# Softmax sums taken from the exp's accumulator on ScalarE to a multiply-and-add pass on VectorE, in a sliding-window attention layer with an RWKV-style FFN

## Chip, cores and metric

One Trainium2 chip, all 8 cores, no traffic between them. The metric is the device time in microseconds of the slowest core. Each core computes one half (2048 rows) of one of four sequences, with its own halo of the neighbouring half, from the raw fp32 inputs.

## The reference

Input x is (4, 4096, 1024) fp32. Layer norm has no gain or bias.

```python
q = (x @ Wq + bq)          # 16 heads of 64
k = (x @ Wk + bk)          # 2 key/value heads of 64, each shared by 8 query heads
v = (x @ Wv + bv)
# each query sees 256 keys: from 128 ahead of it to 127 behind it
scores = jnp.einsum('bgrsd,bgswd->bgrsw', qg, k_win)
probs = jax.nn.softmax(scores, axis=-1)
out = jnp.einsum('bgrsw,bgswd->bgrsd', probs, v_win)
y = layernorm(x + out @ Wo + bo)
# FFN on y, with y_prev the row before
xr = mu_r * y + (1 - mu_r) * y_prev
xk = mu_k * y + (1 - mu_k) * y_prev
r = sigmoid(xr @ W_r.T)
ffn = r * (square(relu(xk @ W_k.T)) @ W_v.T)
result = layernorm(y + ffn)
```

## The kernel before

The program has three phases, each a block of its own, with a barrier between them. All matmuls are bf16 with fp32 sums. Every engine has a queue that it works off in order; the queues are filled by the Python loops, so the order in which functions are emitted is the order of work, and semaphores (the `Chan` objects, named bQK, bEX and so on) tie the queues together.

Phase A projects q, k and v for 2560 rows. It is not touched, nor is phase C, the FFN.

Phase B is the attention: 17 tiles (`tau`) of 128 query rows, each against a band of 384 keys, 16 heads per tile. For each head h of tile tau:

- score (L484, L490): a mask matmul (identity times the band mask) and the score matmul go into one of three PSUM buffers `psc`. A buffer may be overwritten when the exp three heads back is done (bEX).
- exp (L502, function `fex`): ScalarE writes exp(score - 20) as bf16 into `p16`, and with `accum_out` the row's sum into `sall[:, h]`. In the trace this is an ACTIVATE and an ACTIVATION_READ_ACCUMULATOR.
- reciprocal (L515, `frc`): VectorE, one for heads 0 to 7 and one for 8 to 15 of a tile, into `rall`; waits for the exps of its half.
- scale (L529, `fsc`): VectorE, `p16n` = `p16` times `rall`.
- transpose (L551, `ftr`): one DMA transpose for each pair of heads, issued by SyncE when both scales are done, into `pt16`, which holds four pairs.
- AV (L570, L575, `fav2`): six matmuls for a pair of heads, from `pt16` and the transposed values, into the single PSUM buffer `po`.
- cast (L590, `fpo`): VectorE, twice a tile, after pairs 3 and 7, from `po` to `ao16`.
- projection (L607, L611, `fwo`): TensorE, 18 matmuls of 512 columns into `pwo`, once a tile.
- layer norm: z (L622) and its square (L629) on VectorE with accumulators, small statistics, Ln and Exp on ScalarE (L650, L652), and the final write (L659, L672) on VectorE.

A software pipeline lies over this. While the scores and exps of tile tau are made, the scales, transposes and AVs of tile tau-1 (`prev`) run, and the layer norm of tile tau-2 (`prevprev`). The loop over the eight pairs i writes it out by hand: TensorE gets the scores of pair i and, from i = 1 on, the AV of pair i-1 of the tile before; ScalarE the two exps; VectorE the two scales of pair i-1. The layer norm is emitted at i = 3, the reciprocal of the first half at i = 4, and after the loop come pair 7 of the tile before, the second reciprocal and the projection of the tile before.

```python
def emit_stage2(src_st, i):
    sch.emit("vector", src_st["scale"][2 * i])
    sch.emit("vector", src_st["scale"][2 * i + 1])
    sch.emit("sync", src_st["tpe"][i])
    sch.emit("tensor", src_st["avpe"][i])
```

The 8 MB of fp32 weights for the projection and the FFN are loaded from GpSimd's queue at the start of phase B.

Of the kernel before, what the change touches and what calls it, by code (L numbers as in the profile page):

```python
# [8 lines left out]
BF16 = mybir.dt.bfloat16  # L9
bf16 = ml_dtypes.bfloat16  # L10
AF = mybir.ActivationFunctionType
ALU = mybir.AluOpType
# [11 lines left out]
WIN = 384  # L24
# [73 lines left out]
def build_nc(phases=3, astage=9):  # L98
    nc = bass.Bass("TRN2", target_bir_lowering=False)
# [45 lines left out]
    konst = st.enter_context(nc.sbuf_tensor("konst", [128, 8], F32))  # L145
# [10 lines left out]
    with (  # L156
# [22 lines left out]
        sch = Sched()  # L179
# [235 lines left out]
    with (  # L415
# [4 lines left out]
        nc.sbuf_tensor("x32", [128, 2, D], F32) as x32,  # L420
        nc.sbuf_tensor("z32", [128, D], F32) as z32,
        nc.sbuf_tensor("sqd", [128, D], F32) as sqd,
        nc.sbuf_tensor("sall", [128, 16], F32) as sall,
        nc.sbuf_tensor("rall", [128, 2, 16], F32) as rall,
        nc.sbuf_tensor("lnt", [128, 8], F32) as lnt,
# [3 lines left out]
        ExitStack() as bst,  # L429
    ):  # L430
        bQK = Chan(nc, bst, "bQK")
        trs = [Chan(nc, bst, "bTR%d" % i) for i in range(4)]
        bEX = Chan(nc, bst, "bEX")
        bRC = Chan(nc, bst, "bRC")
# [13 lines left out]
        sch = Sched()  # L448
# [8 lines left out]
        prev = None  # L457
        prevprev = None
        for tau in range(NTAU):
            st_ = {"qkpe": [], "exp": [], "scale": [], "tpe": [], "evac": [],  # L460
                   "avpe": [], "po": [], "tail": Sched(), "rc": None, "fx": None}
            vx32 = dX32.post(16)
            def fx(e, tau=tau, vx32=vx32):
                e.wait_ge(dX32.sem, vx32 - 16)
# [7 lines left out]
            for h in range(HEADS):  # L472
                H = 16 * tau + h
                g = h // 8
                ch = h % 8
                hb = 64 * g
                vqk = bQK.post()
                if h % 2 == 0:
                    def fmk2(e, tau=tau, H=H):
                        for dh in range(2):  # L480
                            HH = H + dh
                            if HH >= 3:
                                e.wait_ge(bEX.sem, HH - 2)
                            e.matmul(psc[:, HH % 3, 0:WIN], ident[:, :], maskq[:, :],  # L484
                                     start=True, stop=False)
                    st_["qkpe"].append(fmk2)
                qb = 64 * (h % 2)
                ksrc = k16 if ((h % 2 == 0) == (g == 0)) else k16b
                def fqk(e, tau=tau, h=h, g=g, qb=qb, ksrc=ksrc, H=H):
                    e.matmul(psc[:, H % 3, 0:WIN],  # L490
                             qy[qb:qb + 64, tau, h // 2, :],
                             ksrc[qb:qb + 64, 1 + 128 * tau:1 + 128 * tau + WIN],
                             start=False, stop=True).then_inc(bQK.sem, 1)
                st_["qkpe"].append(fqk)
                vex = bEX.post()
                def fex(e, tau=tau, h=h, H=H, vqk=vqk):
                    e.wait_ge(bQK.sem, vqk)
                    if tau >= 2:
                        e.wait_ge(bSC.sem, 16 * (tau - 2) + h + 1)
                    if tau >= 1:  # L500
                        e.wait_ge(bRC.sem, 2 * (tau - 1) + h // 8 + 1)
                    e.activation(p16[:, tau % 2, h, :], psc[:, H % 3, 0:WIN], AF.Exp,  # L502
                                 bias=konst[:, 0:1],
                                 accum_out=sall[:, h:h + 1]).then_inc(bEX.sem, 1)
                st_["exp"].append(fex)

            rcs = []
            for half in range(2):
                need_ex = 16 * tau + 8 * (half + 1)
                vrc = bRC.post()  # L510
                def frc(e, tau=tau, half=half, need_ex=need_ex):
                    e.wait_ge(bEX.sem, need_ex)
                    if tau >= 2:
                        e.wait_ge(bSC.sem, 16 * (tau - 1))
                    e.reciprocal(rall[:, tau % 2, 8 * half:8 * half + 8],  # L515
                                 sall[:, 8 * half:8 * half + 8]).then_inc(bRC.sem, 1)
                rcs.append(frc)
            st_["rc"] = rcs

            for h in range(HEADS):  # L520
                H = 16 * tau + h
# [12 lines left out]
            for h in range(1, HEADS, 2):  # L534
                H = 16 * tau + h
# [58 lines left out]
            tail = st_["tail"]  # L594
# [86 lines left out]
# [5 lines that stand above are left out]
                for hh, fp in src_st["po"]:  # L686
                    if hh == 2 * i + 1:
                        sch.emit("vector", fp)

            for i in range(8):  # L690
                if i == 3 and prevprev is not None:
                    sch.extend(prevprev["ln"])
                sch.emit("tensor", pq[3 * i])
                sch.emit("tensor", pq[3 * i + 1])
                sch.emit("tensor", pq[3 * i + 2])
                sch.emit("scalar", st_["exp"][2 * i])
                sch.emit("scalar", st_["exp"][2 * i + 1])
                if prev is not None and i >= 1:
                    emit_stage2(prev, i - 1)
                if i == 4:  # L700
                    sch.emit("vector", st_["rc"][0])
# [45 lines left out]
    with (  # L747
# [37 lines left out]
        sch = Sched()  # L785
# [6 lines left out]
        for G in range(NFG):  # L792
            head = Sched()
            tail = Sched()
# [231 lines left out]
def _get_nc():  # L1026
    global _NC_CACHE
    if _NC_CACHE is None:
        _NC_CACHE = build_nc()
    return _NC_CACHE  # L1030
# [62 lines left out]
```

## Time and profile before

| | us |
|---|---|
| median of 2 runs (1094.68 to 1103.86) | 1099.27 |
| the profiled execution | 1100.81 |
| its span, first to last instruction, on the slowest core (core 6) | 1099.3 |
| spans of the eight cores | 1084.8 to 1099.3 |
| TensorE busy / VectorE busy / ScalarE busy | 585.4 / 308.9 / 263.8 |
| first scale of phase B to the z of its last tile | 204.1 to 745.6 |

A span is the time on one core; the time of the run is a little more. Busy time counts the instructions of an engine; the rest is waiting. The attention phase has a pattern that repeats once a tile, so one tile of the timeline, read engine by engine, says what the phase is waiting for. Times in the timeline are microseconds from the start of the span.

### The profile page before, as it was taken

What the parts mean: (1) busy time and instruction counts of PE and PEld (TensorE: products, weight loads), DVE (VectorE), ACT (ScalarE), POOL (GpSimd) and SP (SyncE); (2) the same over time, 40 slices, a digit from 0 to 9 for tenths busy, and PEclk for the clock granted to TensorE, in tenths of its full rate; (3) what the DMA queues carried; (4) which work ended last, traced back from release to release, by engine and by line L of the source; (5) the groups of instructions that cost most, each with busy time, mean ns of one, the idle gap of its engine ahead of it and who ended that gap; (6) DMA issues with size and microseconds to landing.
All of it is one profiled execution on the core that took longest, in us unless ns stands there. A gap on an engine that the chain in (4) does not pass through costs nothing. (4 is left out here: it accounts for less than half of the span.)

```text
span 1099.3 us, 11424 instructions; the slowest of 8 cores (1084.8 to 1099.3 us)
## 1 busy us (share of the span) xinstructions
PE 585.4 (53%) x2796; PEld 225.5 (21%) x2834; DVE 308.9 (28%) x767; ACT 263.8 (24%) x720; POOL 54.8 (5%) x69
## 2 busy tenths in 40 slices
PE   0067665315666556566566655541681781681582
PEld 0022222002222112122222221110330330230231
DVE  0022212003232232332232323234226226216304
ACT  0011101313322333333333233300122122122122
POOL 2000001000000000000000000000020020030030
PEclk9998877556666666666666666665796796786687
DMA  9844432993333333333423233322301201201001
GB/s 124 134 91 74 79 63 44 165 189 82 77 59 76 78 64 76 68 61 74 78 64 76 58 78 71 69 58 48 49 13 64 49 14 64 48 1 77 1 1 77
DMA packets 178142, 75.05 MB, mean 68 GB/s; under 512 B 165920, under 2 KB 166048, under 8 KB 178080
## 3 DMA queue, kind: packets, MB, share of 16 engines
q1 hardware_dynamic: 165248, 48.37, 22.1%
q0 software_dynamic: 12832, 25.96, 12.6%
q8 instruction: 26, 0.43, 0.2%
q14 instruction: 36, 0.29, 0.1%
HBM read 43.01 MB, written 8.39 MB: 47 GB/s over the span
## 5 line engine op out<-in xcount | busy, mean ns | idle before, releaser
L502 ACT ACTIVATE p<-psc,konst 128x384 bf16<-128x384 f32 x272 | 155.6, 577 | 348.0 <-PE psc L490 336.8
L570 PE MATMUL po<-pt,vt 128*64 128x128 bf16 x408 | 63.5, 289 | 181.1 <-DMA pt<-p16n 180.8
L862 PE MATMUL pr<-w16r,xr 128*128 128x512 bf16 x251 | 64.0, 418 | 131.2 <-DVE xk L841 130.8
L484 PE MATMUL psc<-maskq,ident 128*128 128x384 bf16 x272 | 106.2, 427 | 35.3 <-ACT p L502 30.3
L607 PE MATMUL pwo<-w16o,ao 128*128 128x512 bf16 x255 | 93.2, 528 | 28.9 <-DVE ao L590 28.9
L590 DVE CAST ao<-po 128x512 bf16<-128x512 f32 x34 | 23.5, 692 | 240.6 <-PE po L575 240.6
L570 PEld LDWEIGHTS po<-pt,vt 128*64 128x64 bf16 x408 | 36.0, 141 | 216.8 <-issue 216.8
L925 PE MATMUL pr<-w16vf,kact 128*128 128x512 bf16 x250 | 65.0, 421 | 19.6 <-POOL kact L906 13.2
L296 PE MATMUL paP<-xfm,w16k 128*128 128x512 bf16 x40 | 17.5, 618 | 95.1 <-DMA xfm<-x16t 95.1
L529 DVE TENSOR_SCALAR p16n<-p,rall 128x384 bf16<-128x384 bf16 x272 | 65.4, 311 | 0.1
L575 PE MATMUL po<-pt,vt 128*64 128x128 bf16 x408 | 64.9, 292 | 0.0
L366 PE MATMUL paP<-xfm,w16q 128*128 128x512 bf16 (+1 forms) x315 | 60.8, 347 | 3.8 <-DVE k16b L328 3.0
L862 PEld LDWEIGHTS pr<-w16r,xr 128*128 128x128 bf16 x256 | 26.7, 106 | 168.3 <-issue 143.8
L490 PE MATMUL psc<-k,qy 64*128 64x384 bf16 x136 | 58.3, 428 | 0.0
L490 PE MATMUL psc<-k16b,qy 64*128 64x384 bf16 x136 | 58.2, 428 | 0.0
L939 DVE TENSOR_TENSOR g<-pr,r 128x1024 f32<-128x1024 f32 x16 | 19.5, 1220 | 131.4 <-PE pr L925 131.4
L887 PE MATMUL pk<-xk,w16kf 128*128 128x512 bf16 x252 | 56.1, 379 | 0.2
L382 ACT ACTIVATE qy<-paP,bq_s 128x512 bf16<-128x512 f32 (+1 forms) x20 | 12.5, 624 | 172.7 <-PE paP L366 169.9
L502 ACT ACTIVATION_READ_ACCUMULATOR p<-psc,konst 128x1 f32 x272 | 53.3, 196 | 0.0
L906 POOL TENSOR_TENSOR kact<-krelu 128x512 bf16<-128x512 bf16 x32 | 33.3, 1041 | 335.1 <-ACT krelu L898 335.1
L622 DVE SCALAR_TENSOR_TENSOR z<-pwo,x 128x1024 f32<-128x1024 f32 x17 | 20.8, 1224 | 101.6 <-PE pwo L611 101.6
L874 ACT ACTIVATE r<-pr 128x1024 bf16<-128x1024 f32 x16 | 16.4, 1025 | 129.5 <-PE pr L862 129.5
(68 smaller groups left out, 524.0 us busy)
## 6 DMA issues: line engine op xcount, KB each, us to landing
x<-xpad POOLq DMA_DIRECT2D x17, 512.0 KB, 3.8
out<-out SPq DMA_DIRECT2D x16, 512.0 KB, 2.6
x16t<-xpad POOLq DMA_DIRECT2D x5, 1024.0 KB, 9.6
pt<-p16n SPq DMA_TRANSPOSE x136, 2.8
w16q<-wq POOLq DMA_DIRECT2D x1, 2048.0 KB, 29.7
w16o<-wo POOLq DMA_DIRECT2D x1, 2048.0 KB, 18.6
w16r<-wr POOLq DMA_DIRECT2D x1, 2048.0 KB, 30.5
w16kf<-wkf POOLq DMA_DIRECT2D x1, 2048.0 KB, 42.6
```

Source lines behind the costliest of these rows:

```text
L366: last = e.matmul(paP[:, par, 0:ncols], w16q[:, kc, dc * 128:(dc + 1) * 128], xfm[:, kc, 129:129 + ncols], start=(kc == 0), stop=(kc == NC ...
L484: e.matmul(psc[:, HH % 3, 0:WIN], ident[:, :], maskq[:, :], start=True, stop=False)
L490: e.matmul(psc[:, H % 3, 0:WIN], qy[qb:qb + 64, tau, h // 2, :], ksrc[qb:qb + 64, 1 + 128 * tau:1 + 128 * tau + WIN], start=False, stop=Tr ...
L502: e.activation(p16[:, tau % 2, h, :], psc[:, H % 3, 0:WIN], AF.Exp, bias=konst[:, 0:1], accum_out=sall[:, h:h + 1]).then_inc(bEX.sem, 1)
L529: e.tensor_scalar(p16n[:, h, :], p16[:, tau % 2, h, :], rall[:, tau % 2, h:h + 1], None, ALU.mult) \
L570: last = e.matmul(po[0:64, slot * 128:(slot + 1) * 128], lhs, pt16[:, slot_a, c * 128:(c + 1) * 128], start=(c == 0), stop=(c == 2), tile_ ...
L575: last = e.matmul(po[64:128, slot * 128:(slot + 1) * 128], lhs, pt16[:, slot_b, c * 128:(c + 1) * 128], start=(c == 0), stop=(c == 2), til ...
L607: e.matmul(pwo[:, nh * 512:(nh + 1) * 512], ao16[:, tau % 2, kc, :], w16o[:, kc, nh * 512:(nh + 1) * 512], start=(kc == 0), stop=False)
L862: last = e.matmul(pr[:, pru % 2, nh * 512:(nh + 1) * 512], xr16[:, kc, ts * 128:(ts + 1) * 128], w16r[:, kc, nh * 512:(nh + 1) * 512], sta ...
L887: last = e.matmul(pk[:, vwk % 2, 0:512], w16kf[:, kc, dc * 128:(dc + 1) * 128], xk16[:, kc, :], start=(kc == 0), stop=(kc == NCHUNK - 1))
L906: e.tensor_mul(kact16[:, dc, :], krelu[:, 0, :], krelu[:, 0, :]).then_inc(cKA.sem, 1)
L925: last = e.matmul(pr[:, pru % 2, nh * 512:(nh + 1) * 512], kact16[:, kc, ts * 128:(ts + 1) * 128], w16vf[:, kc, nh * 512:(nh + 1) * 512], ...
```

## The change

The exp no longer gives a sum. VectorE gets a new instruction for each head, `fsum`: `tensor_scalar` multiplies the bf16 `p16` by 1.0 into a scratch buffer `psink` that nobody reads, and adds up along the row into `sall[:, h]`. It waits for the exp of its head, for the sum two before it (its `psink` slot), and for the reciprocal of the tile before (its `sall` column). The reciprocal waits for the sums (bSM) instead of the exps. The wait of the exp for the old reciprocal goes. There are 272 new instructions. They are emitted in the loop over pairs, the two of pair i ahead of the scales of pair i-1.

```diff
+        nc.sbuf_tensor("psink", [128, 2, WIN], BF16) as psink,
...
+        bSM = Chan(nc, bst, "bSM")
...
                     if tau >= 2:
                         e.wait_ge(bSC.sem, 16 * (tau - 2) + h + 1)
+                    e.activation(p16[:, tau % 2, h, :], psc[:, H % 3, 0:WIN], AF.Exp,
+                                 bias=konst[:, 0:1]).then_inc(bEX.sem, 1)
+                st_["exp"].append(fex)
+                vsm = bSM.post()
+                def fsum(e, tau=tau, h=h, vex=vex, vsm=vsm):
+                    e.wait_ge(bEX.sem, vex)
+                    if vsm > 2:
+                        e.wait_ge(bSM.sem, vsm - 2)
                     if tau >= 1:
                         e.wait_ge(bRC.sem, 2 * (tau - 1) + h // 8 + 1)
-                    e.activation(p16[:, tau % 2, h, :], psc[:, H % 3, 0:WIN], AF.Exp,
-                                 bias=konst[:, 0:1],
-                                 accum_out=sall[:, h:h + 1]).then_inc(bEX.sem, 1)
-                st_["exp"].append(fex)
+                    e.tensor_scalar(psink[:, h % 2, :], p16[:, tau % 2, h, :], 1.0,
+                                    None, ALU.mult, ALU.add,
+                                    accum_out=sall[:, h:h + 1]).then_inc(bSM.sem, 1)
+                st_["sum"].append(fsum)
...
-                    e.wait_ge(bEX.sem, need_ex)
+                    e.wait_ge(bSM.sem, need_ex)
...
                 sch.emit("scalar", st_["exp"][2 * i])
                 sch.emit("scalar", st_["exp"][2 * i + 1])
+                sch.emit("vector", st_["sum"][2 * i])
+                sch.emit("vector", st_["sum"][2 * i + 1])
                 if prev is not None and i >= 1:
                     emit_stage2(prev, i - 1)
```

VectorE before, from the cast of a tile's first half to the scales behind the layer norm of the next (bRC is the reciprocal, bTR0 to bTR3 the transposes, bAV the AVs; p16n is written by the scale, `x2` is the two heads of a pair):

```order
L590 CAST ao<-po 128x512 [waits bAV,bWO]
L515 RECIPROCAL rall<-sall 128x8 [waits bEX,bSC]
L529 TENSOR_SCALAR p16n<-p,rall 128x384 [waits bRC,bTR0] x2
L529 TENSOR_SCALAR p16n<-p,rall 128x384 [waits bRC,bTR1] x2
L529 TENSOR_SCALAR p16n<-p,rall 128x384 [waits bRC,bTR2] x2
L529 TENSOR_SCALAR p16n<-p,rall 128x384 [waits bRC,bTR3] x2
L590 CAST ao<-po 128x512 [waits bAV,bWO]
L515 RECIPROCAL rall<-sall 128x8 [waits bEX,bSC]
L529 TENSOR_SCALAR p16n<-p,rall 128x384 [waits bRC,bTR0] x2
L529 TENSOR_SCALAR p16n<-p,rall 128x384 [waits bRC,bTR1] x2
L622 SCALAR_TENSOR_TENSOR z,lnt<-pwo,x 128x1024 [waits bWO,dX32,bY]
```

The same stretch of VectorE's queue now (line numbers are those of the changed kernel: L513 is the sum, L526 the reciprocal, L540 the scale, L601 the cast, L633 is z; bEX is the exp, bSM the sum):

```order
L601 CAST ao<-po 128x512 [waits bAV,bWO]
L526 RECIPROCAL rall<-sall 128x8 [waits bSM,bSC]
L513 TENSOR_SCALAR psink,sall<-p 128x384 [waits bEX,bSM,bRC] x2
L540 TENSOR_SCALAR p16n<-p,rall 128x384 [waits bRC,bTR0] x2
L513 TENSOR_SCALAR psink,sall<-p 128x384 [waits bEX,bSM,bRC] x2
L540 TENSOR_SCALAR p16n<-p,rall 128x384 [waits bRC,bTR1] x2
L513 TENSOR_SCALAR psink,sall<-p 128x384 [waits bEX,bSM,bRC] x2
L540 TENSOR_SCALAR p16n<-p,rall 128x384 [waits bRC,bTR2] x2
L540 TENSOR_SCALAR p16n<-p,rall 128x384 [waits bRC,bTR3] x2
L601 CAST ao<-po 128x512 [waits bAV,bWO]
L526 RECIPROCAL rall<-sall 128x8 [waits bSM,bSC]
L513 TENSOR_SCALAR psink,sall<-p 128x384 [waits bEX,bSM,bRC] x4
```

A pair of sums of the running tile now stands ahead of each pair of scales of the tile before, but for the last; at a tile's start it is two pairs of sums ahead of the first scales.

TensorE before, from the middle of a tile; its order is the same in both kernels (psc is the scores, po the AV of the tile before):

```order
L484 MATMUL psc<-maskq,ident 128x384 [waits bEX] x2
L490 MATMUL psc<-k16b,qy 128x384
L490 MATMUL psc<-k,qy 128x384
L570 MATMUL po<-pt,vt 64x128 [waits bTR3]
L575 MATMUL po<-pt,vt 64x128
L570 MATMUL po<-pt,vt 64x128
L575 MATMUL po<-pt,vt 64x128
L570 MATMUL po<-pt,vt 64x128
L575 MATMUL po<-pt,vt 64x128
L484 MATMUL psc<-maskq,ident 128x384 [waits bEX] x2
```

Nothing moved here: an AV that waits for its transpose (bTR3) stands between the scores of two pairs.

## Rows read from the trace of the kernel before

**Rows 1.** The page's first part: busy time, share of the span, instructions

```profile
PE 585.4 (53%) x2796; PEld 225.5 (21%) x2834; DVE 308.9 (28%) x767; ACT 263.8 (24%) x720; POOL 54.8 (5%) x69
```

**Rows 2.** Who waited for whom: us in total, times, longest

```profile
PE po L570 <- DMA pt<-p16n: 180.8, 46, 14.3
...
PE psc L484 <- ACT p L502: 30.3, 55, 1.0
```

**Rows 3.** Timeline of VectorE: start, us, line, operation, count, idle before

```profile
418.00 1.23 DVE L622 SCALAR_TENSOR_TENSOR z<-pwo,x 128x1024 f32<-128x1024 f32 x1 [6.32 <-PE pwo L611]
...
423.80 0.21 DVE L659 TENSOR_SCALAR lnt<-lnt 128x1 f32<-128x1 f32 x1 [2.38 <-ACT lnt L652]
...
424.85 1.00 DVE L529 TENSOR_SCALAR p16n<-p,rall 128x384 bf16<-128x384 bf16 x4
430.80 0.69 DVE L590 CAST ao<-po 128x512 bf16<-128x512 f32 x1 [4.94 <-PE po L575]
...
431.51 1.88 DVE L529 TENSOR_SCALAR p16n<-p,rall 128x384 bf16<-128x384 bf16 x8
...
440.70 0.96 DVE L529 TENSOR_SCALAR p16n<-p,rall 128x384 bf16<-128x384 bf16 x4
448.35 1.23 DVE L622 SCALAR_TENSOR_TENSOR z<-pwo,x 128x1024 f32<-128x1024 f32 x1 [6.69 <-PE pwo L611]
```

**Rows 4.** Timeline of TensorE in the same tile

```profile
428.43 0.28 PE L570 MATMUL po<-pt,vt 128*64 128x128 bf16 x1 [5.13 <-DMA pt<-p16n]
...
430.08 0.32 PE L570 MATMUL po<-pt,vt 128*64 128x128 bf16 x1
...
435.12 0.29 PE L570 MATMUL po<-pt,vt 128*64 128x128 bf16 x1 [3.04 <-DMA pt<-p16n]
...
439.27 0.28 PE L570 MATMUL po<-pt,vt 128*64 128x128 bf16 x1
...
448.03 0.50 PE L484 MATMUL psc<-maskq,ident 128*128 128x384 bf16 x2
...
450.34 0.24 PE L570 MATMUL po<-pt,vt 128*64 128x128 bf16 x1
```

**Rows 5.** The transposes' line on SyncE's queue: ns min/median/max

```profile
L551 SPq DMA_TRANSPOSE pt<-p16n x136: 1209/1210/9669, 204.7 to 733.8; - x136
```

**Rows 6.** Windows: span, us, busy PE PEld DVE ACT POOL, granted clock, DMA

```profile
428.40:432.00 3.60, 3.44 (x20) 1.16 (x20) 1.20 (x5) 1.24 (x4) 0.00 (x0) 0.50 0.21 41
```

**Rows 7.** Groups of the page: count, busy, mean ns, idle before

```profile
L502 ACT ACTIVATION_READ_ACCUMULATOR p<-psc,konst 128x1 f32 x272 | 53.3, 196 | 0.0
```

**Rows 8.** Timeline of ScalarE in the same tile

```profile
423.40 0.29 ACT L652 ACTIVATE lnt<-lnt,konst 128x1 f32<-128x1 f32 x1
...
430.36 0.58 ACT L502 ACTIVATE p<-psc,konst 128x384 bf16<-128x384 f32 x1 [5.52 <-PE psc L490]
430.84 0.19 ACT L502 ACTIVATION_READ_ACCUMULATOR p<-psc,konst 128x1 f32 x1
430.93 0.57 ACT L502 ACTIVATE p<-psc,konst 128x384 bf16<-128x384 f32 x1
...
450.62 0.58 ACT L502 ACTIVATE p<-psc,konst 128x384 bf16<-128x384 f32 x1 [0.38 <-PE psc L490]
```

**Rows 9.** Groups by form: a two-source operation of the FFN phase

```profile
L837 DVE SCALAR_TENSOR_TENSOR xr<-d,mur_s,yfm 128x512 bf16<-128x512 bf16 x32 | 24.1, 752 | 3.7 <-DVE d L833 0.5
```

**Rows 10.** Timeline of VectorE, the last layer norm of the attention phase

```profile
749.87 0.21 DVE L659 TENSOR_SCALAR lnt<-lnt 128x1 f32<-128x1 f32 x1 [0.88 <-ACT lnt L652]
```

**Rows 11.** Timelines of TensorE, GpSimd and VectorE in the second tile

```profile
220.52 0.28 PE L570 MATMUL po<-pt,vt 128*64 128x128 bf16 x1 [14.27 <-DMA pt<-p16n]
...
247.82 0.54 POOL L467 DMA_DIRECT2D x<-xpad  x1 [54.67 <-DMA x<-xpad]
...
248.27 0.69 DVE L590 CAST ao<-po 128x512 bf16<-128x512 f32 x1 [42.26 <-PE po L575]
...
265.09 1.22 DVE L622 SCALAR_TENSOR_TENSOR z<-pwo,x 128x1024 f32<-128x1024 f32 x1 [5.53 <-PE pwo L611]
```

More of the change, by code:

```diff
@@ L459, in build_nc @@
         for tau in range(NTAU):
-            st_ = {"qkpe": [], "exp": [], "scale": [], "tpe": [], "evac": [],
-                   "avpe": [], "po": [], "tail": Sched(), "rc": None, "fx": None}
+            st_ = {"qkpe": [], "exp": [], "sum": [], "scale": [], "tpe": [],
+                   "evac": [], "avpe": [], "po": [], "tail": Sched(), "rc": None,
+                   "fx": None}
             vx32 = dX32.post(16)
```

## The prediction

> **What bounds the kernel now.** The page comes first: no engine is near full, TensorE has 53% of the span, VectorE 28%, ScalarE 24% [rows 1]. So the attention phase is set by waits, and the next view is who waited for whom [rows 2]: TensorE waits 180.8 us, 46 times, for the DMA transposes of the normalised probabilities, and 30.3 us for `exp`. A transpose goes out when VectorE's two scales (L529) are through, so a tile's path is scale, transpose, AV matmul.
>
> The third view is the timeline of one tile, z to z from 418.00 to 448.35 [rows 3], a period of 30.35 us, taken as 30.4. What the reader should see is that VectorE's scales run in blocks: four at 440.70, whose transposes are hidden, since TensorE has the projection between its AV at 439.27 and the next mask matmul at 448.03; four after the layer norm (424.85), eight after the cast (431.51). TensorE waits only at the head of a block (5.13 at 428.43, 3.04 at 435.12) and goes on 1.65 later with the next pair (430.08), since the transposes of a block are issued 1.21 us apart [rows 4, 5]. In this stretch the granted clock is 0.50, that is 1.2 GHz [rows 6]; the loops below are priced from rows at that level, so a TensorE that idles more doesn't lose more there.
>
> **The change, part by part.**
>
> *ScalarE.* 272 accumulator reads of 196 ns go [rows 7]. They overlap the next exp: two exps start 0.57 apart (430.36, 430.93), the first one's read at 430.84 [rows 8]. Without it I take 0.48 apart: 0.09 a pair, under 1 us in the first tile, where only scores and exps run; in the others it is inside the sum below.
>
> *VectorE, the work.* 272 sums of 128x384 bf16 with an accumulator. The trace has none. From below: the scale, same shape, no accumulator. Four scales take 1.00 and eight 1.88 [rows 3], so a further one costs 0.22, a pair 0.56, one 0.34. From above: 512 bf16 in a two-source operation, 0.75 [rows 9]. A line through that and z with its accumulator (1024 in 1.23, rows 3) gives 0.63 for 384. I take 0.6, near that line, since z is the row with an accumulator. 272 x 0.6 = 163 us, and VectorE has far more idle: as work it would hide.
>
> *VectorE, the place.* Here I expect the time to go. The fences of the section on the change show a pair of sums of the running tile ahead of each pair of scales of the tile before. Until now a scale waited only for a reciprocal and an old transpose, both long done, and VectorE ran ahead of TensorE in blocks. Now the scale of pair i-1 stands behind the sum of pair i, which needs exp i and so scores i. On TensorE scores i+1 stand behind AV i-1 (third fence), which needs the transpose of scale i-1. So nothing runs ahead: AV i-1, scores i+1, exp i+1, sum i+1, scale i, transpose i, AV i is one closed chain. Behind each waiting sum are queued two scales, the cast of `po`, the reciprocals and the layer norm; SyncE and then TensorE wait for the scales.
>
> The loop, from rows:
> - start of an AV (428.43) to the first exp of the scores behind it (430.36): 1.93 [rows 4, 8];
> - the second exp starts 0.48 later and lasts 0.58: 1.06;
> - hop from ScalarE to VectorE, 423.40 + 0.29 to 423.80: 0.11 [rows 8, 3];
> - last sum: 0.6;
> - pair of scales: 0.56;
> - end of the first pair, 431.51 + 0.56, to its AV at 435.12: 3.05, the transpose with issue and semaphores [rows 3, 4].
>
> Together 7.31, taken as 7.3 us a pair.
>
> The layer norm is ahead of sums 6 and 7 and can begin when scale pair 1 is done. From 418.00 to 424.85 it takes 6.85 with a wait of 2.38 for ScalarE, which had exps to do; undisturbed that wait is 0.88 [rows 3, 10], so 5.35. Sum 6 can't start before 3.05 + 1.93 + 0.58 + 0.11 = 5.67 after the same moment. It hides, with 0.3 to spare; without that cover it would cost its excess once a tile. Cast and reciprocal are through 1.43 after the last AV of a half (430.08 to 431.51), against 1.93 + 0.58 + 0.11 = 2.62 to the next sum: hidden.
>
> One tile after the change: from the first mask matmul (448.03) to the third exp (450.62) 2.6; then 1.06 + 0.11 + 0.6 + 0.56 + 3.05 = 5.4: the first AV comes at 8.0 (before, 450.34: 2.3). Six loops: 43.8. The scales of pair 7 follow pair 6's directly, its transpose goes out 1.2 later. From its AV (439.27) to the next mask matmul (448.03): 8.8, as now. Sum 8.0 + 43.8 + 1.2 + 8.8 = 61.8 against 30.4: +31.4 us.
>
> Sixteen tiles have scores beside the AVs of the tile before. Fifteen of them: 15 x 31.4 = 471. The first is different: 8 MB of weights and a tile of x are loaded until 247.8, its first AV comes only at 220.52 and the cast behind its fourth at 248.27 [rows 11], some 9.2 a transpose. A loop there is 9.2 + 7.3 - 3.05 = 13.4: AVs at about 224, 237, 251, then 7.3 each to 280, pair 7 at 281, z at 290 against 265.09: +25, taken as 24. First tile: -1. After the last sum the order is as before, and the FFN phase is untouched: 0.
>
> Sum: 471 + 24 - 1 = +494 us. The profiled execution took 1100.8 (its span 1099.3 and 1.5 around it), the median of the runs is 1099.3. 1100.8 + 494 = 1594.8, rounded **1595 us**.
>
> A rule of the Trainium skill bears on the size of the sum. *VectorE: DVE Perf Modes*, "The perf-mode tier table", puts `tensor_scalar` on bf16 in SBUF at four elements a cycle and says nothing of an accumulator. The rows of the plain scale (0.34) are well under the two-source row (0.75), so here the trace agrees for the plain form. By the rule the sum would be as short as the scale, 0.26 less in each of 96 loops: 1570. The forecast keeps 0.6.
>
> **Rivals.**
> 1. *VectorE's idle time takes it: not slower.* 163 us fit into an engine that is 28% busy. What counts then is that the exps free `psc` sooner; the ceiling is TensorE's 30.3 us of waits for them: 1070 if all of it went, about 1097 if one sixth did (0.09 of 0.57). It decides where scores run so far ahead of the AVs that no sum is ever waited for. Against it: an AV between every two score pairs. 3%. The Trainium skill leans this way: *Perfetto Trace Analysis*, "Optimizing Scalar/DVE Operations", calls an operation that either engine can do faster on VectorE where a perf mode serves it.
> 2. *Only the head of a tile is late.* The first AV comes at 8.0 instead of 2.3, the rest goes in blocks again: 16 x 5.7 = +91, 1192 us. For it: the transposes hidden under the projection are laid open in any case. Against it: the sums stand between all pairs. 4%.
> 3. *Two pairs a loop.* If a sum is already done when VectorE comes to every second scale, three loops a tile become run-throughs of 1.65: 15 x (31.4 - 3 x 5.65) + 24 = +241, 1342 us. 3%.
> 4. *The closed chain, but heavier.* A sum of 0.75 no longer keeps up with the exps: the second ends 1.5 after the first exp's result, where now it is 0.48 + 0.6. +0.4 in 96 loops: +40, 1635 us. Inside my range.
>
> **How the numbers follow.** The closed chain has 90%, rival 4 in it. Its size hangs on the loop: a sum of 0.34 gives 1570, and a transpose 0.2 quicker when alone in its queue another 19 or 20 less: 1550; a sum of 0.75 gives 1635; the first tile is good to 10 either way. Range 1540 to 1645. The other cases, 10%, lie below it. Faster by over 2% (2% is about what a measurement of this kernel can tell from no change) 1%, within 2% 2%, slower 97%.
>
> **What would show it.** Right: z rows some 62 us apart; scales in pairs, each behind a wait for `exp`; exps in pairs 7.3 us apart; 7 waits of AVs for the transpose in a tile, each over 3 us; granted clock 0.50 in the loops; VectorE under a third busy; an FFN phase as long as before. Wrong: AVs in blocks of four behind one wait; a sum under 0.34 or over 0.75 us; a layer norm that ends after the exp beside it; other than about 3.05 us from scale to AV.

## The result, and the profile after

The changed kernel takes 1584.5 us (median of 11 runs) where the kernel before takes 1100.0 (10 runs): ratio 1.441, with a 95% interval of 1.437 to 1.446. The forecast was 1595, range 1540 to 1645. The profiled execution took 1583.0 us, its slowest core's span is 1581.5, so +482.2 on the span of before.

First the page's head of the changed kernel, to be laid beside [rows 1]: busy time, share of the span, instructions.

```profile
PE 590.0 (37%) x2796; PEld 224.0 (14%) x2834; DVE 449.9 (28%) x1311; ACT 241.9 (15%) x448; POOL 54.8 (3%) x69
```

VectorE has 141 us more to do than before and still stands at 28%: the span grew with it. TensorE's busy time hardly moved (585.4 to 590.0). Nothing became full; the new time is waiting. Who waited for whom in the changed kernel (us in total, times, longest), beside [rows 2]:

```profile
PE po L581 <- DMA pt<-p16n: 679.9, 132, 19.1
DVE psink L513 <- ACT p L503: 571.9, 132, 19.3
...
DVE ao L601 <- PE po L586: 149.4, 34, 6.5
```

AVs wait for their transposes 132 times and for 679.9 us, before 46 times and 180.8. That one line grew by 499.1 us, somewhat more than the whole loss of 482.2: against it, TensorE's wait for `exp` fell from 30.3 to 12.9 us, and the FFN phase is 8.8 us shorter on this core (see below). The second line is new: VectorE, at the head of a pair of sums, waits for `exp`. Each of the two waits causes the other, as the timeline of VectorE shows. These are its rows in the tile from 661 us on, beside [rows 3]; the number in brackets is the wait ahead of the row:

```profile
662.99 0.55 DVE L513 TENSOR_SCALAR_CACHE_REDUCE psink<-p 128x384 bf16<-128x384 bf16 x1 [0.43 <-ACT p L503]
...
663.47 0.55 DVE L513 TENSOR_SCALAR_CACHE_REDUCE psink<-p 128x384 bf16<-128x384 bf16 x1
...
663.94 0.54 DVE L540 TENSOR_SCALAR p16n<-p,rall 128x384 bf16<-128x384 bf16 x2
670.31 0.55 DVE L513 TENSOR_SCALAR_CACHE_REDUCE psink<-p 128x384 bf16<-128x384 bf16 x1 [5.83 <-ACT p L503]
...
671.26 0.55 DVE L540 TENSOR_SCALAR p16n<-p,rall 128x384 bf16<-128x384 bf16 x2
671.72 1.22 DVE L633 SCALAR_TENSOR_TENSOR z<-pwo,x 128x1024 f32<-128x1024 f32 x1
...
676.34 0.81 DVE L683 TENSOR_SCALAR qy<-z,lnt 128x1024 bf16<-128x1024 f32 x1
677.59 0.55 DVE L513 TENSOR_SCALAR_CACHE_REDUCE psink<-p 128x384 bf16<-128x384 bf16 x1 [0.44 <-ACT p L503]
```

The blocks of four and eight scales are gone; scales come in pairs, each behind two sums, and the sums behind a wait. The layer norm (671.72 to 677.15) lies in the gap, and VectorE still waits 0.44 us behind it: it is hidden, as forecast. TensorE in the same tile and the projection ahead of it, beside [rows 4]:

```profile
649.99 0.28 PE L581 MATMUL po<-pt,vt 128*64 128x128 bf16 x1 [5.51 <-DMA pt<-p16n]
...
651.41 0.29 PE L581 MATMUL po<-pt,vt 128*64 128x128 bf16 x1 [0.89 <-DMA pt<-p16n]
...
659.76 0.50 PE L487 MATMUL psc<-maskq,ident 128*128 128x384 bf16 x2
...
667.60 0.29 PE L581 MATMUL po<-pt,vt 128*64 128x128 bf16 x1 [5.60 <-DMA pt<-p16n]
...
674.88 0.28 PE L581 MATMUL po<-pt,vt 128*64 128x128 bf16 x1 [5.56 <-DMA pt<-p16n]
...
682.12 0.29 PE L581 MATMUL po<-pt,vt 128*64 128x128 bf16 x1 [5.52 <-DMA pt<-p16n]
...
689.69 0.29 PE L581 MATMUL po<-pt,vt 128*64 128x128 bf16 x1 [5.85 <-DMA pt<-p16n]
...
711.52 0.29 PE L581 MATMUL po<-pt,vt 128*64 128x128 bf16 x1 [5.52 <-DMA pt<-p16n]
```

From 667.60 on each row is an AV that waits 5.5 to 5.9 us for its transpose. The seven AVs from there to 711.52 follow each other at 7.24 to 7.57 us, and the six loops between them are 43.9. The granted clock is 0.50 in all six, as forecast. Whoever looks at engine shares alone sees three engines under 40% and no cause; the same wait at regular distance is the mark of a closed chain.

### The profile page after: what moved, and what is told of

It reads as the page before. It is cut to its first block and busy times, and to the rows that moved or that the text cites. A ratio compares the mean times of both kernels' runs of the same rounds, so it can differ in the third digit from the quotient of the medians.

```text
span 1581.5 us, 12238 instructions; the slowest of 8 cores (1573.7 to 1581.5 us)
## 1 busy us (share of the span) xinstructions
PE 590.0 (37%) x2796; PEld 224.0 (14%) x2834; DVE 449.9 (28%) x1311; ACT 241.9 (15%) x448; POOL 54.8 (3%) x69
## 5 line engine op out<-in xcount | busy, mean ns | idle before, releaser
L581 PE MATMUL po<-pt,vt 128*64 128x128 bf16 x408 | 66.8, 302 | 679.9 <-DMA pt<-p16n 679.9
L513 DVE TENSOR_SCALAR_CACHE_REDUCE psink<-p 128x384 bf16<-128x384 bf16 x272 | 139.8, 551 | 573.0 <-ACT p L503 571.9
L503 ACT ACTIVATE p<-psc,konst 128x384 bf16<-128x384 f32 x272 | 143.2, 577 | 783.6 <-PE psc L493 783.6
L487 PE MATMUL psc<-maskq,ident 128*128 128x384 bf16 x272 | 105.3, 470 | 14.1 <-ACT p L503 12.9
L540 DVE TENSOR_SCALAR p16n<-p,rall 128x384 bf16<-128x384 bf16 x272 | 72.3, 315 | 0.0
L586 PE MATMUL po<-pt,vt 128*64 128x128 bf16 x408 | 70.7, 311 | 0.0
L601 DVE CAST ao<-po 128x512 bf16<-128x512 f32 x34 | 23.5, 692 | 149.4 <-PE po L586 149.4
L938 PE MATMUL pr<-w16vf,kact 128*128 128x512 bf16 x250 | 56.2, 379 | 19.5 <-POOL kact L919 13.1
L493 PE MATMUL psc<-k,qy 64*128 64x384 bf16 x136 | 62.7, 461 | 0.0
L493 PE MATMUL psc<-k16b,qy 64*128 64x384 bf16 x136 | 62.6, 460 | 0.0
L470 POOL DMA_DIRECT2D x<-xpad x17 | 9.1, 535 | 963.7 <-DVE z L633 908.5
L618 PEld LDWEIGHTS pwo<-w16o,ao 128*128 128x128 bf16 x272 | 30.3, 121 | 77.2 <-issue 68.0
## 6 DMA issues: line engine op xcount, KB each, us to landing
x16t<-xpad POOLq DMA_DIRECT2D x5, 1024.0 KB, 10.3
```

What stands on the lines that cost most here:

```text
L487: e.matmul(psc[:, HH % 3, 0:WIN], ident[:, :], maskq[:, :], start=True, stop=False)
L493: e.matmul(psc[:, H % 3, 0:WIN], qy[qb:qb + 64, tau, h // 2, :], ksrc[qb:qb + 64, 1 + 128 * tau:1 + 128 * tau + WIN], start=False, stop=Tr ...
L513: e.tensor_scalar(psink[:, h % 2, :], p16[:, tau % 2, h, :], 1.0, None, ALU.mult, ALU.add, accum_out=sall[:, h:h + 1]).then_inc(bSM.sem, 1)
L540: e.tensor_scalar(p16n[:, h, :], p16[:, tau % 2, h, :], rall[:, tau % 2, h:h + 1], None, ALU.mult) \
L581: last = e.matmul(po[0:64, slot * 128:(slot + 1) * 128], lhs, pt16[:, slot_a, c * 128:(c + 1) * 128], start=(c == 0), stop=(c == 2), tile_ ...
L586: last = e.matmul(po[64:128, slot * 128:(slot + 1) * 128], lhs, pt16[:, slot_b, c * 128:(c + 1) * 128], start=(c == 0), stop=(c == 2), til ...
```

## The experiments

The theory: VectorE's queue now holds a scale behind a fresh sum, and TensorE's queue holds fresh scores behind an AV, which closes a chain of 7.3 us a pair. The rival: the 272 new passes themselves, or a contention they make, cost the time.

**e1, sums behind the scales.** In the changed kernel the sums of pair i are emitted behind the scales of pair i-1:

```diff
-                sch.emit("vector", st_["sum"][2 * i])
-                sch.emit("vector", st_["sum"][2 * i + 1])
                 if prev is not None and i >= 1:
                     emit_stage2(prev, i - 1)
+                sch.emit("vector", st_["sum"][2 * i])
+                sch.emit("vector", st_["sum"][2 * i + 1])
```

> Sums of pair i stand behind the scales of pair i-1 instead of ahead of them; same work. Closed-chain theory: scale i now waits for sum i, one pair of slack, so two chains of 7.3 us run interleaved, and the layer norm (5.35 us) now lies between sum 2 and scale 2, on the path. By hand the eight AVs of a tile then come at 6.3, 8.0, 18.9, 20.6, 26.3, 28.5, 33.6, 35.7 and the period is 44.5 us instead of 61.4: 1584 - 15 x 16.9 - 10 = about 1320 us (1290 to 1350). Rival, the added VectorE work or a contention it makes is what costs: no change, near 1580.

Measured: 1308.8 us. From 610.31 to 646.75 TensorE's waits for transposes show the structure that was worked out:

```profile
617.56 0.29 PE L581 MATMUL po<-pt,vt 128*64 128x128 bf16 x1 [3.75 <-DMA pt<-p16n]
...
619.30 0.29 PE L581 MATMUL po<-pt,vt 128*64 128x128 bf16 x1 [1.21 <-DMA pt<-p16n]
...
634.16 0.29 PE L581 MATMUL po<-pt,vt 128*64 128x128 bf16 x1 [4.13 <-DMA pt<-p16n]
...
646.75 0.28 PE L581 MATMUL po<-pt,vt 128*64 128x128 bf16 x1 [9.08 <-DMA pt<-p16n]
```

AV 0 comes 6.3 us behind the projection's last matmul (its row ends at 627.86), AV 2 at 646.75, 18.9 behind it: both as in the expectation, the second with the layer norm on its path. One pair of slack, with the same work, is worth 276 us.

**e2, sums in two bunches.** All eight sums of a half directly ahead of its reciprocal:

```diff
                 if i == 4:
+                    for hh in range(8):
+                        sch.emit("vector", st_["sum"][hh])
                     sch.emit("vector", st_["rc"][0])
...
+            for hh in range(8, 16):
+                sch.emit("vector", st_["sum"][hh])
             sch.emit("vector", st_["rc"][1])
```

> All eight sums of a half stand directly ahead of its reciprocal, so the scales keep the order of the kernel before. Same 272 sums. Closed-chain theory: no scale waits for a fresh exp; only the burst of 8 sums (8 x 0.48 = 3.9 us) delays the second block of scales once a tile, the other burst hides under the projection: 1100 + 16 x 3.9 = 1162 us (1140 to 1185). Rival, the work costs wherever it stands: near 1580.

Measured: 1162.0 us. With every one of the 272 sums in place, 422 of the 484 us are gone. What stays is one longer wait a tile, the one at the head of the block of eight scales: 7.70 us in the row below, 3.04 before [rows 4]; the other, at the head of the block of four, is as it was (5.07 here, 5.13 before).

```profile
614.97 0.29 PE L581 MATMUL po<-pt,vt 128*64 128x128 bf16 x1 [5.07 <-DMA pt<-p16n]
...
626.18 0.29 PE L581 MATMUL po<-pt,vt 128*64 128x128 bf16 x1 [7.70 <-DMA pt<-p16n]
```

**e3, the wait without the work.** The kernel before, with a copy of one column in the place of the sum:

```diff
+                def fsum(e, tau=tau, h=h, vex=vex, vsm=vsm):
+                    e.wait_ge(bEX.sem, vex)
+                    if vsm > 2:
+                        e.wait_ge(bSM.sem, vsm - 2)
+                    e.tensor_scalar(psink[:, h % 2, 0:1], p16[:, tau % 2, h, 0:1], 1.0,
+                                    None, ALU.mult).then_inc(bSM.sem, 1)
```

> The kernel before (sums stay in the exp's accumulator on ScalarE), with only a copy of one column of each exp's result on VectorE, in the place and with the wait that the sum has in the change. So the wait without the arithmetic. Closed-chain theory: loop 7.27 - 0.55 + 0.2 for the smaller operation + 0.18 for the accumulator read back in the exps = 7.1, 96 loops: 1584 - 16 = 1568 us (1545 to 1580). Rival, the arithmetic on VectorE costs: near 1105.

Measured: 1583.5 us, 3 above the range given and the same as the full change. The group of these copies (count, busy, mean ns, idle ahead):

```profile
L514 DVE TENSOR_SCALAR psink<-p 128x1 bf16<-128x1 bf16 x272 | 42.5, 156 | 647.7 <-ACT p L505 647.7
```

42.5 us of work, 647.7 us of waiting in front of it, and the whole loss is back. So the wait alone suffices. Its loops are 7.08 to 7.19 us, where 7.1 was expected. Of the 15.5 us by which the expectation missed, 11.1 lie in the FFN phase: from its last z to the end of the span are 356.0 us, against 344.9 in the changed kernel (the clock matter told below). The rest lies in the attention phase, whose last z comes 10.6 us earlier than in the changed kernel, not 16.

**e4, the work without the wait.** The kernel before, with 256 full sums in the same place, but of the exps of the tile before:

```diff
+                def fsum(e, tau=tau, h=h, vsm=vsm):
+                    if tau == 0:
+                        return
+                    e.wait_ge(bEX.sem, 16 * (tau - 1) + h + 1)
+                    if vsm > 2:
+                        e.wait_ge(bSM.sem, vsm - 2)
+                    e.tensor_scalar(psink[:, h % 2, :], p16[:, (tau - 1) % 2, h, :], 1.0,
+                                    None, ALU.mult, ALU.add,
+                                    accum_out=sdum[:, h:h + 1]).then_inc(bSM.sem, 1)
```

> The kernel before with 256 extra sums of the same shape and in the same place in VectorE's queue, but of the exps of the tile before, which are long done; the result is thrown away. So the arithmetic without the wait. Closed-chain theory: the sums run ahead with the scales, and only the pair of sums at the head of two blocks delays AVs: 2 x 0.96 us a tile, 1100 + 16 x 1.9 = 1131 us (1110 to 1145). Rival, the arithmetic costs: near 1580.

Measured: 1121.0 us. The two waits of a tile are longer by one pair of sums each, 6.10 and 4.02 where [rows 4] have 5.13 and 3.04, and the sums themselves never wait (idle 0.0):

```profile
601.75 0.29 PE L584 MATMUL po<-pt,vt 128*64 128x128 bf16 x1 [6.10 <-DMA pt<-p16n]
...
609.42 0.29 PE L584 MATMUL po<-pt,vt 128*64 128x128 bf16 x1 [4.02 <-DMA pt<-p16n]
```

```profile
L516 DVE TENSOR_SCALAR_CACHE_REDUCE psink<-p 128x384 bf16<-128x384 bf16 x256 | 128.0, 542 | 0.0
```

The time of the run understates this cost, since this run's FFN phase is 8.8 us shorter than that of the kernel before (344.9 and 353.7 us): the last z of the attention phase comes 29 us later (774.6, before 745.6), close to the 31 of the expectation. e3 and e4 are the pair that decides: the wait costs 480 us without the work, the work about 29 without the wait.

**e8, every sum twice.** The changed kernel with a second sum into a scratch buffer ahead of each.

```diff
+                    e.tensor_scalar(psink2[:, h % 2, :], p16[:, tau % 2, h, :], 1.0,
+                                    None, ALU.mult, ALU.add,
+                                    accum_out=sdum[:, h:h + 1])
                     e.tensor_scalar(psink[:, h % 2, :], p16[:, tau % 2, h, :], 1.0,
```

> The changed kernel with every sum issued twice (the first of the two into a scratch buffer). Closed-chain theory: the last sum of a pair ends 3 x 0.48 + 0.55 behind the first exp's arrival instead of 0.48 + 0.55, so 0.96 a loop, 96 loops: 1584 + 92 = 1676 us (1655 to 1695). If the sums hid behind other waits: 1584.

Measured: 1702.3 us, 7 above the range. TensorE's waits:

```profile
718.21 0.28 PE L586 MATMUL po<-pt,vt 128*64 128x128 bf16 x1 [6.99 <-DMA pt<-p16n]
...
726.44 0.29 PE L586 MATMUL po<-pt,vt 128*64 128x128 bf16 x1 [6.51 <-DMA pt<-p16n]
...
734.60 0.28 PE L586 MATMUL po<-pt,vt 128*64 128x128 bf16 x1 [6.45 <-DMA pt<-p16n]
```

A loop is 8.2 us, 0.9 more, close to the 0.96 expected. The expectation missed by 26 us for two reasons. It counted six passages a tile; the head of the tile, where the wait is 6.99 here and 5.60 in the changed kernel, is a seventh, with two pairs of sums ahead of the first scales, so 1.4 more in each of 16 tiles. The other 9 us are the FFN phase (353.7 us here, 344.9 there); the last z comes 110.5 later. So on a closed chain the length of the operation counts in full: the two sums are about 1 us of the 7.3.

**e5, all scales first.** The kernel before, sums on ScalarE, with the 16 scales of a tile directly behind its second reciprocal:

```diff
+            if prev is not None:
+                prev["ahead"] = True
+                for fs in prev["scale"]:
+                    sch.emit("vector", fs)
             for i in range(8):
...
-                sch.emit("vector", src_st["scale"][2 * i])
-                sch.emit("vector", src_st["scale"][2 * i + 1])
+                if not src_st.get("ahead"):
+                    sch.emit("vector", src_st["scale"][2 * i])
+                    sch.emit("vector", src_st["scale"][2 * i + 1])
```

> The kernel before with all 16 scales of a tile directly behind its second reciprocal, ahead of the layer norm and the casts; nothing else moved, sums on ScalarE. If VectorE's order is what sets the attention phase in the kernel before too, both head-of-block waits (5.13 and 3.04 us a tile) go, the next bound is TensorE's own work at 1.6 us a pair: 1100 - 15 x 8.1 = 978 us (950 to 1000). Rival, TensorE waits for something else at once (the single po buffer, the transposes' rate of 1.21 us, the layer norm on ScalarE): 1060 or more.

Measured: 953.2 us, ratio to the kernel before 0.863 (0.859 to 0.867; the kernel before took 1103.2 beside it). The same kernel again, as e5_again: 954.7 and 0.862 (0.859 to 0.865; 1108.7 beside it).

> The kernel of e5_scales_first again, on the same chip and in the same call as e7_casts_first, for the ratio of the two: 953 us (940 to 965).

VectorE's order set the attention phase before the change as well. It is 25 us better than worked out, and the windows (granted clock in the third column from the end) give the reason: the tile was priced at 22.4 us, from rows at the lower clock; some tiles take 18.3 at the full one, and the mean from the first z (264.7) to the last (594.1) is 20.6.

```profile
508.70:531.20 22.50, 19.31 (x99) 6.60 (x98) 9.39 (x29) 10.35 (x34) 0.53 (x1) 0.62 0.75 108
```

```profile
531.50:549.80 18.30, 13.07 (x98) 5.30 (x96) 9.26 (x29) 10.25 (x34) 0.53 (x1) 1.00 0.47 96
```

**e6, the change with scales first.** As e5 on the changed kernel, and the sums behind the layer norm (against the changed kernel, without the lines that e5 shows):

```diff
-                sch.emit("vector", st_["sum"][2 * i])
-                sch.emit("vector", st_["sum"][2 * i + 1])
+                if i == 3:
+                    for hh in range(6):
+                        sch.emit("vector", st_["sum"][hh])
+                if i > 4:
+                    sch.emit("vector", st_["sum"][2 * i])
+                    sch.emit("vector", st_["sum"][2 * i + 1])
                 if prev is not None and i >= 1:
                     emit_stage2(prev, i - 1)
+                if i == 4:
+                    for hh in range(6, 10):
+                        sch.emit("vector", st_["sum"][hh])
```

> The changed kernel (sums on VectorE) with the scales first as in e5, and the sums behind the layer norm: 0 to 5 there, 6 to 9 behind the first cast, the rest in pairs from i = 5 on. Closed-chain theory: no scale stands behind a sum of the same tile's scores, so the 480 us go; VectorE's 7.7 us of sums a tile are hidden, at most 0.5 to 1 us a tile shows at the first cast: 985 us (955 to 1015), same as e5 or 1% slower; if ScalarE's shorter exps help the scores, up to 1% faster. Rival, sums on VectorE cost by themselves: over 1100.

Measured: 992.9 us, ratio 0.899 (0.894 to 0.904; 1103.2 beside it). So sums on VectorE fit, with all 592 us of difference to the change coming from order; but it is 4% behind e5. Two rows of TensorE say where:

```profile
512.78 0.29 PE L581 MATMUL po<-pt,vt 128*64 128x128 bf16 x1 [2.15 <-DVE ao L601]
...
519.65 3.57 PE L618 MATMUL pwo<-w16o,ao 128*128 128x512 bf16 x8 [2.31 <-DVE ao L601]
```

Both wait for a cast, which stands behind sums. In e5 no AV waits for the first cast in such a tile, and the projection waits 1.34 us for the second.

**e7, sums moved away from the casts.** Three ahead of the first cast, seven behind it, four more, the last two behind the second cast (against e6):

```diff
-                    for hh in range(6):
+                    for hh in range(3):
...
-                if i > 4:
-                    sch.emit("vector", st_["sum"][2 * i])
-                    sch.emit("vector", st_["sum"][2 * i + 1])
...
-                    for hh in range(6, 10):
+                    for hh in range(3, 10):
...
+                if 5 <= i < 7:
+                    sch.emit("vector", st_["sum"][2 * i])
+                    sch.emit("vector", st_["sum"][2 * i + 1])
...
                 emit_stage2(prev, 7)
+            sch.emit("vector", st_["sum"][14])
+            sch.emit("vector", st_["sum"][15])
```

> e6 with the sums moved away from both casts: 0 to 2 ahead of the first cast, 3 to 9 behind it, 10 to 13 then, 14 and 15 behind the second cast. In e6 the first cast stood behind the layer norm and six sums (AV 4 waited 2.15 us for it) and the second behind two sums (the projection waited 2.31 us, 1.34 in e5), and the clock fell to 0.5 after the first wait. Theory, it was these two places that made e6 4% slower than e5, not the sums' work: both waits go, and as the scores of a pair take 1.47 us here against 1.61 in e5 (the exps are shorter without their accumulator read), the tile is about 1 us shorter than e5's: about 938 us (920 to 960). Rival, VectorE's extra work costs wherever it is: 975 to 995, as e6.

Measured: 970.0 us, ratio 0.875 (0.872 to 0.878; 1108.7 beside it), against 0.862 of e5_again, measured beside it. A miss: 23 us better than e6, but 32 above the expectation and still slower than e5. Of the 32, 11 lie in the FFN phase, 356.2 us here and 345.0 in e6; the last z comes 34 us earlier than in e6 and 15 later than in e5_again. The AVs' waits for the first cast fell from 33.2 us in e6 to 10.3, over the whole span; the projection's waits for the second did not fall, they are 43.1 us against 38.1 (18.4 in e5_again). VectorE's timeline around the second cast, and TensorE's row behind it:

```profile
514.78 0.55 DVE L513 TENSOR_SCALAR_CACHE_REDUCE psink<-p 128x384 bf16<-128x384 bf16 x1
...
515.25 0.55 DVE L513 TENSOR_SCALAR_CACHE_REDUCE psink<-p 128x384 bf16<-128x384 bf16 x1
...
515.73 0.69 DVE L601 CAST ao<-po 128x512 bf16<-128x512 f32 x1
```

```profile
514.66 0.31 PE L586 MATMUL po<-pt,vt 128*64 128x128 bf16 x1
...
516.88 3.41 PE L618 MATMUL pwo<-w16o,ao 128*128 128x512 bf16 x8 [1.90 <-DVE ao L601]
```

The last AV is done at 514.97, the cast starts at 515.73 behind sums that follow each other without a gap: VectorE is full from the layer norm to here. It is busy 16.8 of the tile's 20.9 us (e5: 9.4 of 22.5), and the rest is waits inside the layer norm and for the projection. I had argued that only two places were wrong; the rival of that run holds for what is left: VectorE has little room in a tile of this length, so the 7.7 us of sums delay something wherever they stand. That reading is argued from these rows; no run separates the sums' work from their place here. Neither of the two versions with sums on VectorE beat e5.

## Why the prediction was right

The mechanism was the forecast one, and each step can be set beside a row. In the tile above:

| step | forecast | measured |
|---|---|---|
| first mask matmul to first AV (659.76 to 667.60) | 8.0 | 7.84 |
| six loops (667.60 to 711.52) | 43.8 | 43.92 |
| AV 6 to AV 7 (649.99 to 651.41) | 1.2 | 1.42 |
| AV 7 to the next mask matmul (651.41 to 659.76) | 8.8 | 8.35 |
| one tile | 61.8 | 61.5 |

Inside a loop two terms were mis-sized and cancelled, and that is luck. The sum counts 0.47, from its start to the start of the next operation, and not 0.6 (a row lasts 0.55, but the next one starts before its end). The hop from ScalarE to VectorE is 0.27 and not 0.11: the first exp starts at 669.47, ends some 0.57 later, and its sum starts at 670.31 (0.84 behind the exp's start in five of the six loops). The forecast took the hop from a row of 128x1; the operation here has 128x384. The rest was as forecast: from an AV to the exp behind it 1.87 against 1.93, and from the start of the scales to their AV 3.56 to 3.66 against 3.61. So 1.87 + 0.84 + 0.48 + 0.47 + 3.61 = 7.27, where 7.31 was summed. The two groups that show the size of an operation with and without the accumulator:

```profile
L513 DVE TENSOR_SCALAR_CACHE_REDUCE psink<-p 128x384 bf16<-128x384 bf16 x272 | 139.8, 551 | 573.0 <-ACT p L503 571.9 <-issue 0.5 <-DVE psink L513 0.3
```

```profile
L540 DVE TENSOR_SCALAR p16n<-p,rall 128x384 bf16<-128x384 bf16 x272 | 72.3, 315 | 0.0
```

The same shape takes 551 ns with the accumulator and 315 without. Keeping away from the table of perf modes (the Trainium skill, *VectorE: DVE Perf Modes*, "The perf-mode tier table") was right by these rows: read as if it covered the accumulating form, it would have given 1570. The time alone would not tell, since 1584.5 lies between 1570 and 1595.

The sum over the program: the projection of the first overlapped tile ends at 264.52 + 0.39 = 264.9 before and at 291.8 after, +26.9 where 24 - 1 = +23 was forecast (the first two tiles together). Inside this first tile the forecast was less good than its sum. It had the AVs at 224, 237 and 251 and the last at 281; they came at 223.98, 244.76, 253.96 and 284.07, so one loop took 20.8 us where 13.4 was worked out, and the next 9.2:

```profile
223.98 0.29 PE L581 MATMUL po<-pt,vt 128*64 128x128 bf16 x1 [18.31 <-DMA pt<-p16n]
...
244.76 0.29 PE L581 MATMUL po<-pt,vt 128*64 128x128 bf16 x1 [19.06 <-DMA pt<-p16n]
```

From the end of the first overlapped tile's projection to the end of the last overlapped one are fifteen tiles: (721.6 - 264.9) / 15 = 30.45 us before, (1212.7 - 291.8) / 15 = 61.39 after, so 15 x 30.94 = +464 where 471 was forecast. TensorE's rows for these four ends, before:

```profile
264.52 0.39 PE L611 MATMUL pwo<-bo,ones 1*128 1x512 bf16 x1
...
721.25 0.38 PE L611 MATMUL pwo<-bo,ones 1*128 1x512 bf16 x1
```

and after:

```profile
291.45 0.39 PE L622 MATMUL pwo<-bo,ones 1*128 1x512 bf16 x1
...
1212.31 0.38 PE L622 MATMUL pwo<-bo,ones 1*128 1x512 bf16 x1
```

The last tile, which has no scores beside it, is unchanged to 0.1 us, as said (from these ends to the last z, at 745.57 and 1236.58).

One more term was mis-sized: "the FFN phase is untouched: 0". From the last z to the end of the span it is 353.7 us before and 344.9 after, -8.8, more than the rest of the error, which nets to -3.0. The FFN's instructions are not changed, and both lengths occur within one execution of the kernel before. The group of the last FFN matmuls, on the slowest core before, on core 1 of the same execution, and on the slowest core after:

```profile
L925 PE MATMUL pr<-w16vf,kact 128*128 128x512 bf16 x250 | 65.0, 421 | 19.6 <-POOL kact L906 13.2 <-DVE g L939 5.9 <-issue 0.2
```

```profile
L925 PE MATMUL pr<-w16vf,kact 128*128 128x512 bf16 x256 | 56.5, 379 | 18.9 <-POOL kact L906 13.0 <-DVE g L939 5.9
```

```profile
L938 PE MATMUL pr<-w16vf,kact 128*128 128x512 bf16 x250 | 56.2, 379 | 19.5 <-POOL kact L919 13.1 <-DVE g L952 6.1
```

Within one execution of the kernel before, cores 0 and 6 have 421 ns and the other six 379; after, all eight have 379. What differs is the granted clock. These are windows over the same 48 matmuls of this group in the kernel before, on core 6 and on core 1, with the clock in the third column from the end:

```profile
976.80:990.20 13.40, 13.27 (x47) 5.23 (x48) 3.87 (x8) 1.74 (x4) 0.00 (x0) 0.79 0.00 0
```

```profile
973.60:984.10 10.50, 10.50 (x48) 4.58 (x48) 3.79 (x8) 1.74 (x4) 0.00 (x0) 1.00 0.00 0
```

The row of the matmuls lasts 13.35 us on core 6, at 0.79, and 10.52 on core 1, at 1.00. Of the phase's four such blocks each takes 12.2 to 13.4 us on core 6 and 10.52 on core 1, together 9 us more. The phase from the last z to the end is 345 us on the slowest cores of e1, e4 and e6, and 354 to 356 on those of e2, e3, e5, e7 and e8. Why the clock falls there on one core and not on another isn't shown. Forecast +494, measured +482.2: +26.9 + 464.1 - 0.0 - 8.8.

The rivals. "VectorE's idle time takes it" falls with e3 and e4: the idle time takes most of the work (29 us of it show), but the work was never the question. "Only the head" (1192) and "two pairs a loop" (1342) fall with the rows of AVs; e1, whose slack of one pair lets two AVs come in each loop, stands at 1309. The heavier sum (0.75) was not there: 0.551.

Left open: one loop of the tile shown is 7.57 instead of 7.24 to 7.3 (682.12 to 689.69); its first sum started 1.19 behind its exp where 0.84 is the rule. What held it isn't shown.

## What to carry to other kernels

Moving an operation to an idle engine costs above all its place in that engine's queue; its duration counts where it lies on the chain (e8) or where the engine has little room left (e7). So ask what it waits for and what stands behind it. If what stands behind releases, through other queues, what it waits for in the next round, the software pipeline is closed and each round costs the sum of all its latencies. Put operations with old inputs ahead of those with fresh ones; done to the kernel before, that alone gave 14%, and with it the moved sums cost 4% (e6) or about 1.5% (e7) over e5, where the change as made cost 44% over its own kernel before.

## What the runs showed of the hardware that I had not expected

- The multiply with an accumulator shows as another operation in the trace, TENSOR_SCALAR_CACHE_REDUCE, 551 ns where the plain multiply of the same shape takes 315, with a read of the accumulator of 83 ns that overlaps the next operation: the next one starts 0.47 us after it. A copy of a single column still takes 156 ns.
- ScalarE's accumulator read costs little although its row says 196 ns: exps of a pair start 0.48 us apart without it and 0.57 with it, and 30.5 us a tile (before) has room for 16 x 0.09. Where TensorE waits for exps instead of transposes it does show: mask matmuls that wait for an exp come 1.62 us apart in e5 (533.01 and 534.63), with the read, and 1.47 in e7 (503.46 and 504.93), without.
- Removing waits gave back more than the waits: the two of a tile were 8.2 us, and e5's mean tile is 9.9 shorter (20.6 for 30.45). The granted clock was higher there: 0.64 over the attention phase before (204 to 745), 0.55 in the changed kernel (204 to 1236), 0.80 in e5 (264 to 594). But absent waits for transposes do not settle the clock by themselves. In e5 a tile takes 18.3 us at a granted clock of 1.00 (2.4 GHz) and the tile before it 22.5 us at 0.62, with the same instructions and no such wait over 0.3 us in either; the faster tile is even the one with more waits of TensorE for exps. In e6 a wait of 2.15 us for a cast is followed by mask matmuls in 0.82 us a pair, where 0.5 is their time ahead of it.
